# Turning k by transposing DMAs instead of TensorE transposes in a linear-attention kernel on 8 cores

## The edit

TensorE's transposes of k into the PSUM tile pTR, the tile and their semaphore go. ScalarE, right after it has evicted the second or the fourth k group of a head, waits for this eviction and for the head before to be through with that half of k_td, and issues a DMA that transposes 128 x 1024 bf16 (256 KB) from k_dim to k_td, both in SBUF. VectorE waits for the DMA where it waited for TensorE and multiplies the half of k_td by the decays in place.

```diff
--- before.py
+++ after.py
@@ -154,7 +154,6 @@
         return es.enter_context(nc.psum_tensor(name, [128, 512], F32))
 
     pP = [ps(f"pP{i}") for i in range(3)]
-    pTR = es.enter_context(nc.psum_tensor("pTR", [128, 1024], BF16))
     pKV = ps("pKV")
     pSC = ps("pSC")
     pO = ps("pO")
@@ -244,13 +243,13 @@
     d_w = [sem(f"d_w{i}") for i in range(NW)]
     d_wf = [sem(f"d_wf{i}") for i in range(NW)]
     d_pn = [sem(f"d_pn{i}") for i in range(2)]
+    d_kt = [sem(f"d_kt{i}") for i in range(2)]
     d_wst = [sem(f"d_wst{i}") for i in range(2)]
     d_xT = [sem(f"d_xT{i}") for i in range(2)]
     d_out = [sem(f"d_out{i}") for i in range(4)]
 
     pe_x = sem("pe_x")
     pe_proj = sem("pe_proj")
-    pe_tr = sem("pe_tr")
     pe_kv = sem("pe_kv")
     pe_sc = sem("pe_sc")
     pe_o = sem("pe_o")
@@ -325,15 +324,6 @@
                     i = e.transpose(pX[half][:, s * 128:(s + 1) * 128],
                                     xntok[tt % 2][:, fc * 128:(fc + 1) * 128], id_bf[:])
                 i.then_inc(pe_x, 1)
-
-        def head_transposes(h, half):
-            e.wait_ge(a_proj, INDEX["k", h, 2 * half + 1] + 1)
-            if 2 * h + half > 0:
-                e.wait_ge(v_tr, 2 * h + half)
-            for s in range(8):
-                c = (half * 8 + s) * 128
-                i = e.transpose(pTR[:, s * 128:(s + 1) * 128], k_dim[:, c:c + 128], id_bf[:])
-            i.then_inc(pe_tr, 1)
 
         def attention(kind, h, c):
             vt = h * T
@@ -415,8 +405,6 @@
             for kind, a, b in order[G]:
                 if kind == "x":
                     x_transposes(a)
-                elif kind == "k":
-                    head_transposes(a, b)
                 elif kind in ("kv", "sc", "o", "ss"):
                     attention(kind, a, b)
                 elif kind == "rb":
@@ -458,8 +446,10 @@
         def attention(kind, h, c):
             n = 4 * h + c
             if kind == "k":
-                e.wait_ge(pe_tr, 2 * h + c + 1)
-                e.tensor_scalar_mul(out=k_td[:, c * 1024:(c + 1) * 1024], in0=pTR[:],
+
+                e.wait_ge(d_kt[c], 16 * (h + 1))
+                half = k_td[:, c * 1024:(c + 1) * 1024]
+                e.tensor_scalar_mul(out=half, in0=half,
                                     scalar1=kdec[:, h:h + 1]).then_inc(v_tr, 1)
             elif kind == "kv":
                 e.wait_ge(pe_kv, n + 1)
@@ -674,6 +664,14 @@
                 dst = k_dim if group == "k" else q_dim
                 e.activation(out=dst[:, gb * 512:(gb + 1) * 512], in_=pP[G % 3][:],
                              func=AF.Silu).then_inc(a_proj, 1)
+                if group == "k" and gb % 2 == 1:
+                    half = gb // 2
+                    if ga > 0:
+                        e.wait_ge(pe_kv, 4 * (ga - 1) + 2 * half + 2)
+                    e.wait_ge(a_proj, G + 1)
+                    e.dma_start_transpose(
+                        out=k_td[:, half * 1024:(half + 1) * 1024].rearrange("p (j d) -> p j d", d=128),
+                        in_=k_dim[:, half * 1024:(half + 1) * 1024]).then_inc(d_kt[half], 16)
             elif group == "v":
                 e.wait_ge(pe_proj, G + 1)
                 dst = O_sb[:, ga * T:(ga + 4) * T].rearrange("p (h t) -> p h t", t=T)
```

## The computation

```python
xn = layernorm(x)                                    # per core: 2048 x 2048
q, k, v = split(silu(xn @ w_qkv.T))                  # 16 heads of 128
def step(kv, blk):                                   # lightning attention, block after block
    qi, ki, vi = blk
    o_inter = (qi * q_decay) @ kv
    qk = (qi @ ki.T) * diag_decay
    o_intra = qk @ vi
    kv_new = block_decay * kv + (ki * k_decay).T @ vi
    return kv_new, o_inter + o_intra
out = norm_w * (out * rsqrt(mean(out * out) + 1e-6))
gate = sigmoid(xn @ w_gate.T)
s = (gate * out) @ w_out.T
soft = sigmoid(pweight) - sigmoid(nweight)           # 4 planes, summed to one weight
weight = sum(soft * exps * sigmoid(mask)) * scale
g = silu(xn @ weight.T + bias)
x = x + s * g
```

## The kernel as it stood

| what | before |
|---|---|
| median of 3 runs | 1477.73 us (1477.66 to 1477.82) |
| the profiled execution's own time | 1478.26 us |
| its span (slowest core) | 1476.5 us |
| TensorE busy | 1435.1 us, 97% |
| VectorE busy | 735.0 us, 50% |
| ScalarE busy | 507.1 us, 34% |
| GpSimd busy | 134.1 us, 9% |
| TensorE in the chain that ended last | 92% |
| DMA queue of GpSimd's loads (software) | 109.06 MB, 44.0% of 16 engines' span |
| DMA queue of the others (hardware) | 67.47 MB, 13.8% |

### Profiler output for the unedited kernel

How to read it: one execution, slowest core, us unless ns; L and a number is a source line. 1 busy time by engine, 2 the same in 40 slices (tenths; PEclk the granted TensorE clock), 3 DMA queues, 4 the chain that set the end, 5 groups by cost and what they waited for, 6 DMA issues and landing times.

```text
span 1476.5 us, 21506 instructions; the slowest of 8 cores (1471.9 to 1476.5 us)
## 1 busy us (share of the span) xinstructions
PE 1435.1 (97%) x7736; PEld 695.6 (47%) x7736; DVE 735.0 (50%) x1244; ACT 507.1 (34%) x590; POOL 134.1 (9%) x372
## 2 busy tenths in 40 slices
PE   2999999999999999999999999999999999999998
PEld 1555544544454454455544444545444444444443
DVE  4673567655556664457665455565322322322324
ACT  4433344454434444345445444542211011011010
POOL 4551000001000000100000010000000000000000
PEclk9999999999999999999999999999999999999999
DMA  9921777576867757867678587562143343343341
GB/s 220 280 95 26 122 119 132 107 133 117 136 112 125 140 97 128 145 122 131 108 127 146 112 140 129 101 136 90 29 140 101 103 139 102 104 138 102 106 123 57
DMA packets 46471, 177.90 MB, mean 120 GB/s; under 512 B 5280, under 2 KB 13472, under 8 KB 34080
## 3 DMA queue, kind: packets, MB, share of 16 engines
q0 software_dynamic: 20736, 109.06, 44.0%
q1 hardware_dynamic: 25632, 67.47, 13.8%
HBM read 260.40 MB, written 25.17 MB: 193 GB/s over the span
## 4 chain that ended last, share of the span: by engine, by line
PE 92%; DVE 3%; DMA 2%; issue 1%; POOL 1%; SPq 0%; DVEq 0%; ACT 0%; POOLq 0%; ACTq 0%
PE pP L411 72%; PE pP L407 14%; DMA xtile<-x 2%; DVE kv_f L476 1%; PE pTR L335 1%; PE pSS L376 1%; PE pO L370 1%; PE pSC L354 1%; PE pKV L346 1%; PE pO L368 1%; DVE sT L489 1%; DVE pnr L508 0%; DVE wacc L443 0%; PE pO L325 0%; PE pSS L325 0%
## 5 line engine op out<-in xcount | busy, mean ns | idle before, releaser
L411 PE MATMUL pP<-xnT,wsl 128*128 128x512 bf16 x4096 | 915.2, 379 | 0.0
L411 PEld LDWEIGHTS pP<-xnT,wsl 128*128 128x128 bf16 x4096 | 396.3, 98 | 452.8 <-issue 0.6
L718 ACT ACTIVATE pnr<-pnr 128x2048 bf16<-128x2048 bf16 x128 | 243.9, 1906 | 107.5 <-DMA pnr<-pn 107.5
L411 PE MATMUL pP<-O_sb,wsl 128*128 128x512 bf16 x1024 | 223.5, 379 | 0.0
L602 DVE TENSOR_TENSOR s<-pP,rsq_rep 128x512 f32<-128x512 f32 x64 | 44.2, 691 | 270.2 <-PE pP L411 270.2
L697 ACT ACTIVATE g_t<-pP,biasW 128x512 bf16<-128x512 f32 x64 | 44.0, 688 | 366.0 <-PE pP L411 366.0
L407 PE MATMUL pP<-wsl,xnT 128*128 128x512 bf16 x768 | 168.2, 379 | 0.0
L411 PEld LDWEIGHTS pP<-O_sb,wsl 128*128 128x128 bf16 x1024 | 100.2, 98 | 120.8
L407 PEld LDWEIGHTS pP<-wsl,xnT 128*128 128x128 bf16 x768 | 74.6, 98 | 87.8
L476 DVE SCALAR_TENSOR_TENSOR kv_f<-kv_f,bd,pKV 128x128 f32<-128x128 f32 x224 | 77.6, 347 | 76.2 <-PE pKV L346 57.1
L508 DVE TENSOR_TENSOR pnr<-pnr 128x2048 bf16<-128x2048 bf16 x64 | 78.1, 1220 | 46.5 <-ACT pnr L718 46.5
(11 more groups left out here) (91 smaller groups left out, 891.3 us busy)
## 6 DMA issues: line engine op xcount, KB each, us to landing
pnr<-pn POOLq DMA_DIRECT2D x64, 1024.0 KB, 10.2
wsl<-wproj POOLq DMA_DIRECT2D x48, 512.0 KB, 11.7
xtile<-x SPq DMA_DIRECT2D x16, 1024.0 KB, 16.1
xT_fc<-xT SPq DMA_DIRECT2D x16, 1024.0 KB, 6.5
outT<-outb SPq DMA_DIRECT2D x64, 256.0 KB, 2.5
wffn_scr<-wst SPq DMA_DIRECT2D x64, 128.0 KB, 2.2
wsl<-wffn_scr SPq DMA_DIRECT2D x16, 512.0 KB, 7.0
wsl<-wout POOLq DMA_DIRECT2D x16, 512.0 KB, 5.2
```

The lines of the kernel that those rows point to most:

```text
L411: i = e.matmul(pP[G % 3][:], wsl[w % NW][:, c * 128:(c + 1) * 128], rhs[:, c * T + b * 512:c * T + (b + 1) * 512], start=(c == 0), stop=(c ...
L718: e.activation(out=half, in_=half, func=AF.Tanh, scale=0.5).then_inc(a_pn, 1)
```

## On the chip

Slower: a run takes 2.1% more time than it did.

The changed kernel took 1510.4 us (median) against 1477.8 us: ratio 1.0214, 95% interval 1.0194 to 1.0234, so slower by 2.1%.

A forecast was written before the change was run, and what follows sets the result against it. TensorE was taken to bound the kernel through the heads' projections, one matmul group waiting on the next. 1477.7 us less 14.4 for the transposes, plus 1.7 for late loads of pn, gave 1465 us, range 1460 to 1530.

The forecast's parts named there:

- TensorE is relieved of 14.4 us: Heads' projections: eight transposes per half of k, 0.45 us, leave TensorE's chain; 32 halves give 14.4 us, about 1%.
- The DMA lands in 5 to 9 us: Each half of k: estimated landing of the 256 KB transposing DMA, between a plain store's 2.5 us and a 1 MB load's 10.2.
- So it is hidden, since TensorE needs each half only 12.5 us after it can start: Ordinary head: with 0.75 us for the multiply, each half has some 12.5 us to land before TensorE waits.
- VectorE stands a few microseconds and gives that back from its idle time: VectorE, in order, waits a few microseconds for the DMA and makes that up from idle time; not on the path there.
- Late loads of pn hold up ScalarE, 1 to 2 us in all: Some later pn loads hold up ScalarE, whose evictions have two spare banks, about 7 us; 1 to 2 us allowed in all.
- The rival: Small pieces land after 17 us; TensorE stands 3.8 us in each of 12 heads, 46 us, about 1509 us; slower overall 0.38.

## Looking back

### Why the prediction of a faster kernel was wrong

The forecast was 1465 us (1460 to 1530), faster by 0.9%; measured was 1510.4 us, slower by 2.1% (ratio 1.0214, interval 1.0194 to 1.0234). **The main cause is the place of VectorE's wait for the transposing DMA:** in an engine that works in order, it stood ahead of the kv steps (VectorE's updates of the attention state from TensorE's products k^T v) for which TensorE waits next. With VectorE's multiply of the second half alone moved behind the first kv step, TensorE's waits for these steps fell from 20.8 to 4.5 us, and the ratio to the kernel before from 1.0214 to 1.0106: 16 us, half of the 32 us by which the change was slower. Nearly as much is one stall in head 0, where the DMA shared its engines with a burst of loads; its 15 us are read from the trace. Since TensorE was also relieved of 14.4 us, some 15 us more than these two were lost; the end of this section is about them.

- *TensorE is relieved of 14.4 us.* Right. Without the loads of the FFN's weights (pn, 64 of 1 MB) and with both multiplies later in VectorE's order, the changed kernel took 0.9898 (0.9876 to 0.9919) of the time before, 14.8 us less; without these loads alone it took 1.0083, so the later multiplies are worth 27 us there. The kernel before was not run without the loads.
- *The DMA lands in 5 to 9 us.* Right for heads 1 to 15 (3.1 to 9.2 us). Wrong for the second half of head 0: 22.6 us, beside loads that filled 92% of the engines' time; with these held back, 3.1 us. TensorE stood 13.2 us there and then ran at a lower clock (0.82 over the next 12 us); 15 us in all. Holding these loads back did not gain the time: they met the next DMA, and TensorE stood 13.6 us there.
- *So it is hidden, since TensorE needs each half only 12.5 us after it can start.* This step failed. The prediction took the deadline from TensorE's use of the half, but the half was waited for by VectorE, whose deadline is its next task that TensorE needs. In head 5 before the change VectorE's multiply of the second half started at 415.91, VectorE worked without a pause up to the kv step of the first half at 419.30, and its result was there 1.3 us before TensorE's next kv product began at 422.20. A DMA started at 412.6 thus had some 4.5 us, not 12.5. In the changed kernel's head 5 it took 4.9 and started 1.7 us late besides, and TensorE stood 2.75 us. The lines before the change:

```profile
415.91 0.75 DVE L462 TENSOR_SCALAR k_td<-pTR,kdec 128x1024 bf16<-128x1024 bf16 x1 [5.59 <-PE pTR L335]
...
419.30 0.29 DVE L471 COPY kv_f<-pKV 128x128 f32<-128x128 f32 x1
419.69 1.25 DVE L476 SCALAR_TENSOR_TENSOR kv_f<-kv_f,bd,pKV 128x128 f32<-128x128 f32 x3
...
422.20 0.43 PEld L346 LDWEIGHTS pKV<-O_sb,k_td 128*128 128x128 bf16 x4
```

- *VectorE stands a few microseconds and gives that back from its idle time.* Wrong for the same reason: its busy share is 50%, but its idle time lies in other places than its wait. It stood 167 us ahead of its multiplies of k, against 103 us for TensorE's transposes before, and the extra came ahead of work on the path.
- *Late loads of pn hold up ScalarE, 1 to 2 us in all.* The mechanism was right, its size unclear: ScalarE's idle time for pn rose from 107.5 to 172.0 us. In head 5 VectorE's wait put off one load of pn by 4.6 us, and ScalarE issued the second half 1.7 us late, behind a tanh that waited for a load issued in time which landed later beside the transposing DMA. The share of all this in the loss was not measured alone.
- *The clock* was left out of the sum. TensorE was busy 9.0 us longer than the removed transposes leave; 6.8 of them are work at 1.2 GHz, during or right behind its longer waits (mean granted clock 0.991, not 1.000).
- *The rival: small pieces, landing after 17 us, TensorE standing 3.8 us in each of 12 heads, 1509 us.* The time came out, but by luck: the first clause was right (1024 packets of 256 B and 32 of 4 B), the landing was not; with a plain DMA of the same bytes in 144 packets the kernel took 1.0011 (1.0000 to 1.0022) of the time before. TensorE did not wait for k in these heads, but for VectorE's kv steps.

What made the case hard to see is a feedback. VectorE's wait delays the loads that would run beside the DMA: in head 5 the next load of pn was issued 7.0 us after the second k eviction before the change, 11.6 us after it in the changed kernel, and 4.0 us after it with both multiplies later. With both multiplies later, and the loads of head 0 held back, TensorE's waits for kv steps shrank to 6.3 us, but the loads came earlier, the DMAs landed after up to 24 us, TensorE waited 36.4 us for k, and the kernel took 1531 us at best. Issuing the DMAs beside the kernel before, with nobody waiting, cost 10 us, 7.0 of them by a wait that only this experiment has; ScalarE's idle time for pn stayed at 105.2 us. So ScalarE's time for issuing and the traffic alone explain little.

With the second multiply later, and less the 15 us of head 0, the kernel would be about where it was before, 15 us above the 1463 us that it took without the loads of pn. In the trace of the kernel with the second multiply later some 10 us of these are further short waits of TensorE, net of 2.7 us that went with the transposes (for VectorE's masked scores 6.5 us against 1.9 before the change, for kv steps 4.5 against 1.6, for its gated output 2.9, for ScalarE's evictions of v 2.3), the rest longer busy time. Open is what lies behind them: VectorE's wait for the first half, the late loads of pn, or both.

### What to carry to other kernels

When work moves from an engine to a DMA, find who waits for the DMA, and take the deadline from that engine's next instructions in its order, not from the engine that uses the data in the end. Put the wait as late in that order as the use allows, and look again: an engine that no longer stands issues its other loads earlier, and these may be what the DMA then runs beside. A landing time read where the engines are half idle says little about a burst; look for the one place where the new DMA meets one.

### What the runs showed of the hardware

- A transposing DMA of 256 KB in SBUF landed after 3.1 us alone, mostly after 7 to 8 us beside one load of 1 MB, and after 22.6 us where loads filled 92% of the engines' time (up to 24.4 us in the kernel with both multiplies later); a plain one of the same bytes after 2.3 us alone and 13.1 us in the burst that cost the transposing one 22.6.
- The Trainium skill ("DMA: Bandwidth & Descriptors", section "Queues, rings and completion order") says that each DMA engine takes its queues in turn, a packet at a time, where a packet is a group of typically 9 to 17 descriptors. In direction the runs agree: in the same burst a DMA of 1056 of the profile's packets took 22.6 us, one of 144 took 13.1, far from in proportion, so their number is not all of it. No run here shows how the profile's packets relate to those groups.
- ScalarE's queue was taken for 1.25 to 1.5 us, in 29 of 32 cases, by the issue of a transposing DMA (2.35 at most) and for 0.47 to 0.51 us by a plain one; with the loads of head 0 held back, where the DMA before it was still on its way, one issue took 8.17 us.
- After TensorE's stall of 13.2 us the granted clock was 0.82 over the next 12 us, though TensorE was busy for 11.35 us of them.
